# The mask of a cross attention moved to TensorE, and half of the exponentials of two cross attentions taken per head

### Which function is being tuned?

```python
def _L0_xattn_ref(query, key, value, attn_mask, key_padding_mask, Wq, bq, ...):
    q, k, v = ...                                        # 16 heads of 8
    scores = jnp.einsum('bhtd,bhsd->bhts', q, k) * SCALE
    scores = scores + attn_mask[None, None, :, :]
    scores = jnp.where(key_padding_mask[:, None, None, :], -jnp.inf, scores)
    weights = jax.nn.softmax(scores, axis=-1)
    attn_out = jnp.einsum('bhts,bhsd->bhtd', weights, v)
    return attn_out.transpose(0, 2, 1, 3).reshape(B, T, C) @ Wout.T + bout

x = x + _L0_xattn_ref(_layernorm(x), ctx_1024, ctx_1024, mask_SxS2_ff0, mask_BxS2_bf0, ...)
```

### What does the change do?

- First cross attention: the mask, clamped at -1e30, is multiplied by the identity on PE and opens each bank (`start=True`); the scores are added to it (`start=False`). DVE's addition is gone. Bank 2 is opened after the keys and values, bank 0 after the key copies, bank 1 after the queries, bank 3 between the third and fourth scores. The transpose and the queries use bank 3 for that, so the transpose waits for the value copy as well.
- Both cross attentions: quarters 1 and 3 are `shifted`, with four exponentials per quarter on ACT and no subtraction on DVE.
- The splitting of the pairs (five small DVE operations) moves from before the first cross attention of stream 0 to after the normalization of stream 1 in it; the onehot work of POOL and DVE moves to L1_ffn_weights.
- TURNS and HUMS are other tables: the set bits of HUMS, one zero matmul each, go from 67 + 35 to 59 + 29.

```diff
-SHIFTED = {"L1_attn": (0, 1, 2, 3), "L2_attn": (0, 1, 2, 3)}
+MASKED = -1.0e30
+MASK_STEPS = 3
+SHIFTED = {"L1_attn": (0, 1, 2, 3), "L2_attn": (0, 1, 2, 3), "L1_xattn": (1, 3), "L0_xattn": (1, 3)}
...
+        def query_bank(z, c):
+            return z.bank[3][:, S:2 * S] if c.mask else z.bank[1][:, 0:S]
+
+        def mask_pe(z, c, t):
+
+            nc.tensor.matmul(z.bank[t][:, 0:4 * c.nk].rearrange("p (j k) -> p j k", j=4), ident,
+                             z.cmask.unsqueeze(1).broadcast_to([128, 4, SC]), start=True, stop=False)
+
         def score_pe(z, c, t):
...
-            return nc.tensor.matmul(z.bank[t][:, 0:4 * c.nk], queries[rs, :], z.kTx[rs, :, 0:c.nk], start=True,
-                                    stop=not c.window)
+            return nc.tensor.matmul(z.bank[t][:, 0:4 * c.nk], queries[rs, :], z.kTx[rs, :, 0:c.nk],
+                                    start=not c.mask, stop=not c.window)
...
             for t in range(QUARTERS):
+                if c.mask and t == 3:
+                    mask_pe(z, c, t)
                 ins = score_pe(z, c, t)
...
-                    if c.mask:
-                        if t == 0:
-                            dve.wait_ge(mask_set, 2)
-                        nc.vector.tensor_tensor(scores(t), scores(t), z.cmask.unsqueeze(1).broadcast_to([128, 4, SC]),
-                                                ALU.add).then_inc(z.sem["s_mask"], 1)
-                        yield
-                        dve.wait_ge(*at("s_mask", t + 1))
...
                     keys_values_pe(pe, c, z, z.ctxT)
+                if c.mask:
+                    yield
+                    pe.wait_ge(mask_set, MASK_STEPS)
+                    mask_pe(z, c, 2)
+                    yield
                 yield from hums(z, 2 if c.kind == "rope" else 1, 5)
-                flip_pe(pe, at, z, z.xn)
+                if c.mask:
+                    pe.wait_ge(*at("k_ready", c.k_steps))
+                    mask_pe(z, c, 0)
+                    yield
+                    pe.wait_ge(*at("v_ready", 1))
+                flip_pe(pe, at, z, z.xn, bank=3 if c.mask else 2)
...
-                nc.tensor.matmul(z.bank[1][:, 0:S], w(c.pre + "_wq"), z.xnT, start=True,
+                nc.tensor.matmul(query_bank(z, c), w(c.pre + "_wq"), z.xnT, start=True,
                                  stop=True).then_inc(z.sem["q_psum"], 1)
                 yield
-                yield from hums(z, 2, 2)
+                yield from hums(z, 1 if c.mask else 2, 2)
+                if c.mask:
+                    mask_pe(z, c, 1)
+                    yield
...
+            if c.name == "L0_xattn" and z.i == 1:
+                yield from split_pairs_dve(dve)
...
-            if name == "L0_ffn" and z.i == 0:
+            if name == "L1_ffn_weights" and z.i == 0:
                 dve.wait_ge(setup_g, 10)
                 nc.vector.tensor_reduce(onehot[:, NSAMP:NSM], onehot[:, 0:NSAMP], AX.X, ALU.add).then_inc(mean_set, 1)
...
-                nc.gpsimd.tensor_scalar(masks, pad_flags, -3.0e38, 4.0, ALU.mult, ALU.mult).then_inc(mask_set, 1)
+                nc.gpsimd.tensor_scalar(masks, pad_flags, MASKED, None, ALU.mult).then_inc(mask_set, 1)
...
+                nc.gpsimd.tensor_scalar(masks, masks, MASKED, None, ALU.max).then_inc(mask_set, 1)
```

More of the change, by code:

```diff
@@ L154 @@
                                             y_psum=1, h_res=1, x_done=1)),
-    "L0_xattn": merged(dict(xs_ready=1), LNT, HEADS_STEPS("L0_xattn"), END, CROSS, dict(s_mask=4)),
+    "L0_xattn": merged(dict(xs_ready=1), LNT, HEADS_STEPS("L0_xattn"), END, CROSS),
     "L0_ffn": merged(LNT, dict(r_psum=1, r_step=7, y_psum=1, x_done=1)),
@@ L194 @@
 V_BIAS = ["L0x", "L1a", "L1x", "L2a"]
-TURNS = [[0, 1, 1, 1, 3, 3, 1, 2, 3, 3, 1, 6, 1, 1, 4, 1, 1, 1, 1, 7, 4, 2, 1, 1, 1, 1, 1, 1, 2, 3, 4, 2, 2, 5, 2, 1, 1, 3, 1,
[20 rows of a table removed]
-HUMS = ['0000001000010000000110111111110000000110111111111111000111000001100111011100010000101010000000000000000000000000000000000000001101011011111000000000000000001000000000000000001101100110001101000000000100001110010100000',
-        '01000000000010101000110001001100001100000100000000100100100000001000000011000000000000000000000000000000000000000000001100010000000010000000000000000000000100001000100110000010000100000000000001101101001']
+TURNS = [[0, 1, 2, 2, 3, 5, 1, 1, 2, 1, 1, 6, 1, 1, 4, 1, 2, 8, 4, 1, 1, 3, 2, 1, 1, 1, 2, 2, 1, 1, 1, 1, 1, 1, 2, 7, 1, 1, 1,
[20 rows of a table added]
+HUMS = ['0000100001010111000000010000000000010011111111110111000110000010010011111100001001110011100000000000000000000000000000000000011001000001011000000000000001000000000000001000010111100010001001000000000000001100011010000',
+        '00000100000010110000000000000010000000000000000100101000101000001110000001000000000000000000000000000000000000000000110000100001000000000000000000000000001000010000000101000010000000100010000110001000100']
 HUM_START = 8
@@ L549, in build @@
             "L0_attn": Heads("L0_attn", "L0a", S, "window"),
-            "L0_xattn": Heads("L0_xattn", "L0x", SC, "cross", mask=True),
+            "L0_xattn": Heads("L0_xattn", "L0x", SC, "cross", mask=True, shifted=SHIFTED["L0_xattn"]),
             "L1_attn": Heads("L1_attn", "L1a", S, "rope", shifted=SHIFTED["L1_attn"]),
-            "L1_xattn": Heads("L1_xattn", "L1x", SC, "cross"),
+            "L1_xattn": Heads("L1_xattn", "L1x", SC, "cross", shifted=SHIFTED["L1_xattn"]),
             "L2_attn": Heads("L2_attn", "L2a", S, "top", shifted=SHIFTED["L2_attn"]),
@@ L776, in heads_pe @@
             else:
-                pe.wait_ge(mask_set, 2 + len(V_BIAS))
+                pe.wait_ge(mask_set, MASK_STEPS + len(V_BIAS))
                 nc.tensor.matmul(y, v_bias[c.pre][:, :], w(c.pre + "_wo"), start=True, stop=False)
@@ L820, in heads_act @@
                     yield
-                flip_act(act, at, z, z.xnT)
+                flip_act(act, at, z, z.xnT, bank=3 if c.mask else 2)
                 yield
@@ L824, in heads_act @@
                 act.wait_ge(*at("q_psum", 1))
-                nc.scalar.activation(z.qT, z.bank[1][:, 0:S], ACT.Identity, bias=col(c.pre + "_bq")).then_inc(z.sem["q_ready"], 1)
+                nc.scalar.activation(z.qT, query_bank(z, c), ACT.Identity, bias=col(c.pre + "_bq")).then_inc(z.sem["q_ready"], 1)
                 yield
@@ L854, in rope_dve, with split_pairs_dve @@
             yield
+        def split_pairs_dve(dve):
+            dve.wait_ge(pairs_raw_in, 16)
+            for k in range(PARTS):
+                if k:
+                    dve.wait_ge(pairs_split, 2 * k - 1)
+                    nc.vector.tensor_tensor(Sorted.raw[:, k, :], Sorted.raw[:, k - 1, :], Sorted.raw_bf[:, k - 1, :],
+                                            ALU.subtract).then_inc(pairs_split, 1)
+                    yield
+                    dve.wait_ge(pairs_split, 2 * k)
+                nc.vector.tensor_copy(Sorted.raw_bf[:, k, :], Sorted.raw[:, k, :]).then_inc(pairs_split, 1)
+                yield
         def heads_dve(dve, at, z, c):
@@ L2295, in constants_pool @@
                                         ALU.add).then_inc(mask_set, 1)
+                pool.wait_ge(mask_set, 2)
+                nc.gpsimd.tensor_scalar(masks, masks, MASKED, None, ALU.max).then_inc(mask_set, 1)
                 for pre in V_BIAS:
@@ L2312, in constants_pool @@
                 return True
-            if name == "L0_xattn" and z.i == 0:
+            if name == "L1_ffn_weights" and z.i == 0:
                 pool.wait_ge(consts_in, 16)
```

### What does the profiler show before the change?

The page is one execution under the profiler, slowest core; times in us unless marked ns, Lnnn a source line. Parts: engine busy times, 40 slices in busy tenths (PEclk is TensorE's granted clock), DMA queues, the critical chain, the costliest instruction groups (busy, mean ns, idle before and its releaser), DMA issues.

```text
span 225.6 us, 5339 instructions; the slowest of 8 cores (224.9 to 225.6 us)
## 1 busy us (share of the span) xinstructions
PE 213.4 (95%) x2037; PEld 158.9 (70%) x2037; DVE 141.4 (63%) x475; ACT 120.9 (54%) x342; POOL 40.3 (18%) x93
## 2 busy tenths in 40 slices
PE   7999989989999998999999999999999999999995
PEld 3456547748999864575788655567987876769994
DVE  5267699682791078448844555997697247576564
ACT  2554478233320119996955436996479563554431
POOL 4044610110000030022013231003344220110000
PEclk9999999999999999999999999999999999999999
DMA  6999979980000049100000000000000000000000
GB/s 112 282 336 327 346 199 282 313 302 3 0 3 1 3 161 323 77 0 4 0 3 1 3 0 1 0 3 3 0 3 0 3 1 1 3 0 0 3 0 23
DMA packets 4614, 17.64 MB, mean 78 GB/s; under 512 B 1259, under 2 KB 2155, under 8 KB 3822
## 3 DMA queue, kind: packets, MB, share of 16 engines
q1 hardware_dynamic: 4590, 17.31, 24.6%
HBM read 17.13 MB, written 0.13 MB: 76 GB/s over the span
## 4 chain that ended last, share of the span: by engine, by line
PE 52%; issue 19%; DVE 15%; ACT 6%; DMA 3%; POOL 2%; SPq 1%; POOLq 0%
PE ps L611 7%; PE ps L603 6%; PE ps L1338 3%; PE ps L1357 3%; PE ps L1358 3%; PE ps L492 3%; DMA small<-in_small 3%; PE ps L569 2%; ACT p L669 2%; DVE smx L707 2%; POOL rstd L473 2%; DVE p L1892 2%; PE ps L1514 2%; PE ps L504 2%; PE ps L1518 2%
## 5 line engine op out<-in xcount | busy, mean ns | idle before, releaser
L473 POOL TENSOR_TENSOR rstd<-mv,neghalf 128x1 f32<-128x1 f32 x34 | 18.7, 551 | 131.4 <-DVE mv L469 127.9
L492 PE MATMUL ps<-zeros_bf 128*128 128x512 bf16 x102 | 30.7, 384 | 0.0
L603 PE MATMUL ps<-consts,p 128*128 128x128 f32 (+1 forms) x128 | 19.9, 283 | 1.8 <-ACT p L669 1.0
L603 PEld LDWEIGHTS ps<-consts,p 128*128 128x128 f32 (+1 forms) x128 | 13.9, 144 | 8.4 <-ACT p L669 3.6
L685 ACT COPY pT<-ps 77x512 f32<-77x512 f32 (+1 forms) x32 | 18.8, 638 | 1.0 <-PE ps L603 1.0
L669 ACT ACTIVATE p<-ps,smx 128x128 f32<-128x128 f32 x64 | 18.9, 456 | 0.2 <-DVE smx L707 0.2
L707 DVE TENSOR_REDUCE smx<-ps 128x4 f32<-128x308 f32 (+1 forms) x32 | 17.9, 575 | 1.5 <-PE ps L569 1.0
L721 DVE RECIPROCAL on<-ps 128x128 f32<-128x128 f32 x10 | 9.5, 954 | 11.9 <-PE ps L611 11.9
L1057 PE MATMUL ps<-p,w_all 128*128 (+1 forms) x128 | 16.4, 277 | 0.0
L611 PE MATMUL ps<-pT,spread 128*32 128x128 f32 (+1 forms) x320 | 16.2, 279 | 0.0
L1057 PEld LDWEIGHTS ps<-p,w_all 128*128 128x128 f32 x128 | 15.2, 192 | 0.6 <-DVE p L1274 0.2
(11 more groups left out here) (360 smaller groups left out, 474.3 us busy)
## 6 DMA issues: line engine op xcount, KB each, us to landing
w_all<-in_w SPq DMA_DIRECT2D x4, 1536.0 KB, 16.6
w_all<-in_w SPq DMA_DIRECT2D x1, 3076.0 KB, 12.4
w_all<-in_w SPq DMA_DIRECT2D x1, 2048.0 KB, 15.3
w_all<-in_w SPq DMA_DIRECT2D x5, 256.0 KB, 9.9
w_all<-in_w SPq DMA_DIRECT2D x1, 768.0 KB, 9.7
w_all<-in_w SPq DMA_DIRECT2D x1, 512.0 KB, 6.3
wide_bias<-in_wide_bias SPq DMA_DIRECT2D x1, 384.0 KB, 7.5
wt<-in_qw SPq DMA_DIRECT2D x1, 384.0 KB, 4.7
```

Of the source, the lines that this page charges most:

```text
L473: nc.gpsimd.tensor_tensor(z.rstd, z.mv[:, 1:2], neghalf[:, :], ALU.pow).then_inc(z.sem["rstd"], 1)
L492: nc.tensor.matmul(z.bank[bank][:, a:512], zeros_bf[:, 0:128], zeros_bf[:, a:512], start=True, stop=True)
L603: ins = nc.tensor.transpose(z.bank[t][0:c.nk, j * S:(j + 1) * S], z.p[:, t, j * c.nk:(j + 1) * c.nk], ident)
```

### How long did it take before?

| what | us |
|---|---|
| median of 3 runs | 227.64 (227.40 to 227.72) |
| the profiled execution, its own time | 227.64 |
| span of its slowest core | 225.6 |
| PE busy | 213.4 (95%), 2037 matmuls |
| PE weight loads | 158.9 (70%) |
| DVE busy | 141.4 (63%), 475 instructions |
| ACT busy | 120.9 (54%), 342 instructions |
| POOL busy | 40.3 (18%), 93 instructions |
| zero matmuls of L492 (hums) | 102 |

### What was expected?

The prediction took DVE, then PE, to set the pace where the change acts, with ACT short of room in L1_xattn. L0_xattn about -0.2 and L1_xattn +1.2 gave +1.0, so 228.6 us, range 225.9 to 230.4.

### Faster or slower?

Change in run time: +0.99%.

The changed kernel takes 229.51 us (median of 7 runs, 229.21 to 231.08) against 227.73 us for the kernel before in the same comparison. The two medians are 1.8 us apart (a ratio of 1.0078); over all the runs of the comparison the ratio is 1.0099, with a 95% interval of 1.0084 to 1.0113, because the runs of after scatter upwards. It is slower by about 1%.

The account below looks back on a forecast made before the run.

Parts of the forecast that it names:

- Mask products of 0.53 us on PE, eight of them, only partly hidden: L0_xattn: eight float32 products of 308 columns add 4.2 us to PE, only part fitting where PE waited or hummed.
- 3 us of DVE relief in L0_xattn: L0_xattn: eight mask passes (3.8 us) and four subtractions (1.9 us) leave DVE, giving some 3 us of relief.
- No room on ACT in L1_xattn, +1.2 us: L1_xattn: per-head exponentials add 2.5 us on ACT, about 1.6 without room; the other stream hides a third, leaving +1.2.
- The constants out of the chain before the router, at least 0.15 us: Before the router: two onehot operations leave the chain, the second alone 0.15 us.
- The strongest way to the other side: Mask products replace hums and idle time, L0_xattn gives back 2 us, L1_xattn loses nothing: 225.7 us; chance of faster 0.30.

### Why was the prediction right about the side and low in size?

**The outcome.** Slower by 1.0 us was forecast, at 228.6; measured were 229.51 against 227.73 us, ratio 1.0099. The side and the range (225.9 to 230.4) held. The make-up did not: of about 2 us, 0.75 came from a place that was never looked at, and the largest term of the forecast nearly vanished. The two terms computed, -0.2 for the first cross attention (L0_xattn) and +1.2 for the second (L1_xattn), measured +0.55 and +0.29. That they add up to +0.84 where +1.0 was forecast is luck: one missed by 0.75 one way, the other by 0.91 the other way.

**The main causes** are three of like size, each shown by a run. First, a list of small set-up operations on POOL (key biases, mask, value biases) was moved ahead of the first 1/std of the feed-forward in L0_attn, and a third mask step of 0.60 us was added to it. The list starts when the input `small` has landed from DMA, 9.3 to 11.1 us by core, so cores where it lands late make their 1/std wait. With only this order put back the kernel took 228.76 us and not 229.51. Second, L0_xattn itself takes 18.10 us and not 17.55, because the mask products cost PE more than DVE's relief gives back; with the mask in bfloat16, a quarter of the time per product, it took 17.09. Third, the part behind L0_ffn costs 0.7 us; with its old order, old zero matmuls and old exponentials put back, the blocks behind L0_ffn took 143.7 us and not 144.4, and L2_attn, whose code is untouched, 20.52 and not 21.03.

**Mask products of 0.53 us on PE, eight of them, only partly hidden.** Right in size, 0.52 us for one in the chain, and right that they eat the relief of DVE, but mis-sized in sum. The forecast gave L0_xattn -0.2 us; it measured +0.55. Nor does -0.2 follow from its own figures: 3 us of relief against 4.2 us of products is +1.2, less 0.15 or somewhat more for the constants, and how much of the products would fit into waits and zero matmuls was left without a number. What they replaced in the block were 0.99 us of idle PE and 10 zero matmuls. With the mask in bfloat16 (0.13 us per product) the block took 17.09 us, so their width alone costs 1.01. Not foreseen was that the fourth product stands between the scores, which run side by side when they stand together: three take 0.72 us, the product 0.72 (and not 0.52), and the fourth score 0.71 by itself. Yet putting it ahead of all four gave 18.30 us, as the first maximum then came 0.5 us later. The block has two limits, PE's work and the way from the first scores through DVE and ACT, and sparing one exposes the other.

**3 us of DVE relief in L0_xattn.** Too high. Sparing DVE the four subtractions alone, in the kernel before, shortened the block by 0.40 us for 1.9 us of DVE time. With all 5.7 us taken off DVE, the new order and the mask products in bfloat16 the block was still only 0.46 us shorter than before. From 33.2 us on PE had been busy 10.26 of 10.30 us before, and that half did not shrink with DVE. Together with the +1.01 for the products' width that makes the +0.55 measured.

**No room on ACT in L1_xattn, +1.2 us.** Right as a mechanism, wrong for this change. (The working itself, 1.6 us of exponentials without room of which the other stream hides a third, gives 1.1 and not 1.2.) With only the exponentials of L1_xattn changed and the old order kept, the block took 16.87 us instead of 15.83 on undisturbed cores: +1.04, with ACT in the chain from 104 to 115.4 us. But four exponentials took 0.86 us in that chain where one over the whole quarter took 0.36, 0.5 more and not 0.6; and in the changed kernel the block measured only +0.29 us, with L1_attn ahead of it 0.29 us shorter. There PE does 1.08 us of products of the next block where it would wait; that this is what hides the exponentials is read off the chain, and no run changed it alone. The step that failed is that the cost was read with the old order, while the diff replaced the order. On the price itself the Trainium skill gives, in "ScalarE: Activation LUTs", section "Rules for kernel authors", about 0.3 us per instruction and 0.83 ns per element; an estimate from that row is 0.36 us for one over 77 columns and 1.5 us for four. In the trace one lasts 0.33 us, close to it, but four in a row overlap, and there the traces decide: 0.86 us in that chain, and 1.05 by the 4.2 us for which sixteen of them were busy in L0_xattn.

**The constants out of the chain before the router, at least 0.15 us.** The block behind the router, L0_ffn, went from 36.23 to 36.10 us, which agrees; no run changed this alone.

**The strongest way to the other side**, that the products replace idle time and zero matmuls nearly completely and L1_xattn loses nothing, at 225.7 us. L1_xattn came near it. In L0_xattn PE's idle time went to nothing and its zero matmuls from 13 to 3, as this view had it, but nothing was given back, since the products and the split scores are more work than that.

**What was left out.** The prediction treated the new tables of order as given for the two cross attentions and neutral elsewhere. Together they were worth more (0.75 on POOL in L0_attn, 0.5 in L2_attn) than what was measured in the two cross attentions (0.55 and 0.29). Why L2_attn is longer in its new order is not settled: ACT stands in its chain from 140.6 to 152.9 us where DVE and PE stood before, with nearly the same busy time (17.1 and 17.0 us). Whether the order or the fewer zero matmuls do it was not separated either.

### What carries over to other kernels?

When a diff replaces the order of many steps, cut both traces at a write that every block makes and compare block by block before explaining anything; the loss may lie in a block whose code is untouched. A set-up list that waits for a transfer should stand behind the small operation that the chain needs from the same engine, or the spread of the transfer's arrival becomes the spread of the cores. A busy time moved from one engine to another is worth what the order around it allows: with the same exponentials a block grew by 1.04 us in the old order and by 0.29 in the new one, where other work stood in PE's wait.

### What did the runs show of the hardware?

- Half clock followed a short pause of PE, and on some cores only. With per-head exponentials in L1_xattn alone, all cores had 0.64 us of idle PE from about 114.5 us on; the granted clock was 0.50 from 118 to 134 us on two of eight, and the kernel took 236.39 us instead of 227.63. In the changed kernel 1.63 us of idle PE on one core was followed by about 3 us at half clock, and 1.23 us on another core was not. "TensorE: Matmul & The Clock Gate" in the Trainium skill names two levels, 1.2 and 2.4 GHz (section "What's actually happening"); both traces agree, with granted clocks of 0.50 and 1.00, and with values between them only at the edges of the fall.
- Four products of 32 rows and 308 float32 columns take 0.77 us together; one of them alone, with products over all 128 rows on both sides, takes 0.71.
- Apart from such falls, the length of a block is the same on all eight cores to some hundredths of a microsecond: L0_xattn of after is 18.10 us on each. Nearly all the spread between the cores (226.1 to 227.6 us at full clock) was there by the end of L0_attn, 25.51 to 27.02 us. About half of it hangs on the landing of one transfer: with the list that waits for it put back, that end spread over 0.76 us.
